# All-nodes stage: the residual rows are added by TensorE in the bank of the turn back, and ScalarE copies the sum out

### Which function is being tuned?

```python
h = jnp.maximum(_layernorm(x, axis=-1), 0.0)
...
gi = out @ Wih + bih
gh = x @ Whh + bhh          # x is h here
ir, iz, i_n = jnp.split(gi, 3, axis=-1)
hr, hz, h_n = jnp.split(gh, 3, axis=-1)
r = jax.nn.sigmoid(ir + hr)
z = jax.nn.sigmoid(iz + hz)
n = jnp.tanh(i_n + r * h_n)
return (1.0 - z) * n + z * x
...
x = x + _L3_gnn_ref(h, ...)
```

### What was edited?

The addition on VectorE is taken out. TensorE's turn back begins with a product of the 125 by 125 identity with the YD rows, 512 columns of float32, into the whole bank; the four turns are then products that add to the bank instead of transposes that write it. The added product doesn't wait for the combined rows of the unit ("d f"), but for the bank to be free. ScalarE copies the bank to the output buffer, in its program behind the copy of the turned rows (`ht`) and the r gate of the next unit, and signals "d o".

```diff
@@ scalar
+                def output(i, n, k):
+                    act.wait_ge(sem("d back"), i + 1)
+                    if not (isinstance(i, int) and i < 2):
+                        act.wait_ge(sem(f"d written {k}"), 32 * n)
+                    nc.scalar.activation(OD[k], rows(PS[0][:])[0:DP], ACT.Copy).then_inc(sem("d o"), 1)
...
                         ht(i + 2, (j + 2) % 4)
                     if unit_exists(i + 1):
                         gate_r(i + 1, 1 - k)
+                    if began(i - 2):
+                        output(i - 2, n - 1, k)
...
+                output(UNITS - 2, UNITS // 2 - 1, 0)
+                output(UNITS - 1, UNITS // 2 - 1, 1)
@@ tensor
-                def back(i, k):
-                    pe.wait_ge(sem("d f"), i + 1)
+                def back(i, k, y):
                     if not (isinstance(i, int) and i == 0):
                         pe.wait_ge(sem("d o"), i)
+                    nc.tensor.matmul(PS[0][0:DP, :], ident[0:DP, 0:DP], y[0:DP].rearrange("p c d -> p (c d)"), start=True, stop=False)
+                    pe.wait_ge(sem("d f"), i + 1)
                     for j in range(4):
-                        ins = nc.tensor.transpose(PS[0][0:DP, j * P:(j + 1) * P], FD1[k][:, j * DP:(j + 1) * DP], ident[:])
+                        ins = nc.tensor.matmul(PS[0][0:DP, j * P:(j + 1) * P], FD1[k][:, j * DP:(j + 1) * DP], ident[:], start=False, stop=(j == 3))
                     ins.then_inc(sem("d back"), 1)
...
-                        back(i - 1, 1 - j % 2)
+                        back(i - 1, 1 - j % 2, YD[(j + 7) % CYCLE])
                 units(pe, body)
-                back(UNITS - 1, 1)
+                back(UNITS - 1, 1, YD[(UNITS - 1) % CYCLE])
@@ vector
-                def output(i, n, k, j):
-                    dve.wait_ge(sem("d back"), i + 1)
-                    if not (isinstance(i, int) and i < 2):
-                        dve.wait_ge(sem(f"d written {k}"), 32 * n)
-                    nc.vector.tensor_tensor(OD[k], rows(PS[0][:])[0:DP], YD[j][0:DP], ALU.add).then_inc(sem("d o"), 1)
...
-                    if began(i - 2):
-                        output(i - 2, n - 1, k, (j + 6) % CYCLE)
...
-                output(UNITS - 2, UNITS // 2 - 1, 0, (UNITS - 2) % CYCLE)
-                output(UNITS - 1, UNITS // 2 - 1, 1, (UNITS - 1) % CYCLE)
```

### What does the profiler show before the change?

How to read it: one execution, slowest core, us unless ns; L and a number is a source line. 1 busy time by engine, 2 the same in 40 slices (tenths; PEclk the granted TensorE clock), 3 DMA queues, 4 the chain that set the end, 5 groups by cost and what they waited for, 6 DMA issues and landing times. The chain is left out here.

```text
span 2757.7 us, 27166 instructions
## 1 busy us (share of the span) xinstructions
PE 1895.1 (69%) x5928; PEld 938.1 (34%) x5928; DVE 1974.4 (72%) x3542; ACT 987.6 (36%) x1677; POOL 1566.5 (57%) x1463
## 2 busy tenths in 40 slices
PE   2459999996666645425563226387777798888885
PEld 1324444443444422212221113144444233333332
DVE  6948777875888845655554758789996677777773
ACT  0000000000211124425452007466665466666663
POOL 3666666774555536657772213266663156578864
PEclk9969999998777767767776558699999799999998
DMA  2124344443222113311111433222232444454451
GB/s 72 26 77 125 118 132 132 121 129 72 48 48 48 44 46 111 114 42 26 25 25 28 132 124 114 76 66 84 83 83 62 124 126 128 129 133 134 134 133 40
DMA packets 154298, 242.29 MB, mean 88 GB/s; under 512 B 45017, under 2 KB 72900, under 8 KB 153381
## 3 DMA queue, kind: packets, MB, share of 16 engines
q1 hardware_dynamic: 111870, 203.58, 24.3%
q0 software_dynamic: 38400, 37.35, 7.6%
q10 hardware_dynamic: 3958, 0.63, 0.1%
HBM read 183.38 MB, written 66.71 MB: 91 GB/s over the span
## 5 line engine op out<-in xcount | busy, mean ns | idle before, releaser
L1148 POOL DMA_INDIRECT G<-ta,ST x400 | 392.2, 981 | 221.0 <-issue 114.5
L1033 PE MATMUL ps<-big,W0S 128*128 128x512 f32 x800 | 354.2, 596 | 7.6 <-DVE big L1073 7.6
L2245 POOL DMA_INDIRECT out_dram<-XG,SCT x200 | 224.3, 1121 | 145.2 <-issue 144.0
L970 POOL DMA_INDIRECT G<-in_x_dram,ST x200 | 198.2, 991 | 88.5 <-issue 64.7
L890 ACT ACTIVATE SQ<-XC 128x512 f32<-128x512 f32 x100 | 62.6, 626 | 516.3 <-DVE XC L885 516.3
L1033 PEld LDWEIGHTS ps<-big,W0S 128*128 128x128 f32 x800 | 149.3, 191 | 178.0 <-issue 170.0
L2238 POOL DMA_INDIRECT XD<-tb,ST x120 | 149.4, 1245 | 97.2 <-ACT ST L1142 62.7
L919 DVE TENSOR_TENSOR_SCAN S<-FL,CR,ps 64x512 f32<-64x512 bf16 x100 | 127.7, 1277 | 91.6 <-PE ps L1056 89.7
L1153 PE MATMUL ps<-ident,H 128*128 128x128 f32 x300 | 59.7, 333 | 187.8 <-DVE H L906 187.8
L72 ACT ACT_TABLE_LOAD x57 | 73.1, 1283 | 319.6 <-PEq L68 315.5
L978 POOL DMA_INDIRECT XG<-in_x_dram,ST x136 | 138.0, 1015 | 77.8 <-issue 46.0
(11 more groups left out here) (454 smaller groups left out, 4986.4 us busy)
## 6 DMA issues: line engine op xcount, KB each, us to landing
ta<-XD SPq DMA_DIRECT2D x50, 256.0 KB
Y<-XD SPq DMA_DIRECT2D x50, 256.0 KB, 2.4
W0S<-ew_d SPq DMA_DIRECT2D x25, 512.0 KB
TY<-rcnt_d SPq DMA_DIRECT2D x25, 512.0 KB
ta<-in_x_dram SPq DMA_DIRECT2D x25, 500.0 KB, 5.6
tb<-in_x_dram SPq DMA_DIRECT2D x25, 500.0 KB, 6.3
G<-in_x_dram SPq DMA_DIRECT2D x50, 224.0 KB
out_dram<-XG SPq DMA_DIRECT2D x50, 224.0 KB
```

The source lines that it names most:

```text
L970: nc.gpsimd.indirect_dma_start(G[k][:, c, :], None, x, bass.IndirectOffsetOnAxis(ap=ST[k][:, 0, c:c + 1], axis=0)).then_inc(sem(f"l0 src l ...
L1033: ins = nc.tensor.matmul(PS[2 + 2 * h + m][:], W0S[:, g, 2 * m:2 * m + 2, :].rearrange("p l o -> p (l o)"), MASKED[h][g], start=(g == 0), ...
L1148: nc.gpsimd.indirect_dma_start(G[k][:, c, :], None, table, bass.IndirectOffsetOnAxis(ap=ST[k][:, 0, c:c + 1], axis=0)).then_inc(sem(f"{nam ...
L2245: nc.gpsimd.indirect_dma_start(out, bass.IndirectOffsetOnAxis(ap=SCT[:, k, c:c + 1], axis=0), ROW[k][:, c, :], None, bounds_check=N - 1, o ...
```

### How long did it take before?

| | before |
|---|---|
| time, median of 3 runs | 2755.61 us (2753.26 to 2757.49) |
| the profiled execution | 2759.34 us, span 2757.7 us |
| TensorE busy over the span | 1895.1 us (69%) |
| VectorE busy | 1974.4 us (72%) |
| ScalarE busy | 987.6 us (36%) |
| GpSimd busy | 1566.5 us (57%) |
| addition L2158, 50 of them | 34.0 us, 680 ns each, first at 1807.9, last at 2134.1 |
| addition to addition, two units on, while GpSimd gathers | 2045.92 to 2059.95 us |
| addition to addition, one unit on, near the end of the stage | 2111.62 to 2117.35 us |
| mean granted TensorE clock | 0.85 over the span; 1.00 in every stretch of 1810 to 2134 us |

### Faster or slower?

The edit cost 0.72% of the run time.

The changed kernel takes 2775.93 us (median, 2774.33 to 2778.17); before, beside it, 2756.77 us. The ratio is 1.0072, 95% interval 1.0059 to 1.0085: slower by 19 us, inside the forecast range and on its side.

The account below looks back on a forecast made before the run. VectorE looked like the limit of the all-nodes stage at 7.0 us a unit, but its addition stood in a wait. ScalarE's copy, +13 us, and TensorE's product, 5 us, summed to +18 us: 2773 us, range 2760 to 2786.

Parts of the forecast that it names:

- The addition stands in VectorE's wait for the squares: All-nodes stage: VectorE waits for ScalarE's squares even without the addition, so nearly nothing of 50 x 0.68 = 34 us comes off.
- The copy costs 0.6 us in each of about 22 units with roots: ScalarE's unbroken chain from r gate to tanh, every second unit: the copy adds 0.6 us, +13 us; elsewhere it hides.
- TensorE's product costs 6 x 0.83 = 5 us in the last units: About six last units, 5.73 us each and bound by TensorE: the two-pass product adds 0.83 us each, 5 us.
- In the steady part TensorE would still end in time at 6.6 us a unit: Steady part of the stage: TensorE with the product needs 5.7 + 0.8 = 6.6 us and still ends in time.
- The later release of the row buffer: Biasing, centring, squares and tanh follow the copy: a loop of about 6.8 us, as long as units without roots, taken as 0.
- The strongest way to faster: Moved biasing no longer stretches VectorE; both kinds of unit shorten to 6.6 us, about 2743 us; chance of faster 0.10.

### Why was the prediction right, and where it was off?

The change makes the kernel slower, 1.0072 (1.0059 to 1.0085), for two reasons, each shown by a run of its own. TensorE's part (the product with the row buffer, and turns that add to the bank) raises the loop of TensorE's program and the tanh from 5.73 to 7.02 us a unit; alone, with VectorE copying the bank out, the kernel took 2768.6 us against 2754.3 before. And ScalarE's copy stands in the unbroken chain of every second unit, those in which ScalarE also takes the roots of the variances: 7.05 to 7.55 us. With the copy moved before the r gate in those units the changed kernel took 2768.2 us, 1.0043 of the kernel before beside it and no longer 1.0072. What was removed from VectorE gave nothing back in this change.

The prediction's steps:

- The addition stands in VectorE's wait for the squares and its 34 us come off nothing: right for the 0.47 of its 0.68 us that a run took away. With the addition cut to an eighth of its columns the kernel took 2755.9 us, the kernel before 2756.1, and the wait for the squares behind it read 0.90 us in place of the work. A busy share of 94% didn't make VectorE the limit of what this operation is worth.
- The copy costs 0.6 us in each of about 22 units with roots, 13 us: right in mechanism, somewhat large. By the timelines it is 0.50 us in 20 such units, 10 us, because the copy starts before the r gate's 0.68 us are over. In the units without roots it hides, as forecast: behind it ScalarE still waits 0.51 us for TensorE.
- TensorE's product costs 6 x 0.83 = 5 us in the last units: the mechanism held, the term was too small. The price is 1.30 us, not 0.83, since the turns were overlooked: as products that add to the bank they take eight passes (1.04 us) where the transposes took four (0.60 us). In the six of the last eight units that took 5.73 us this makes 6 x 1.30 = 7.8 us. Over all eight the loss is 8.75 us (47.97 to 56.72); 8.26 of it came with TensorE's part alone, and the rest is the copy in a unit with roots. The Trainium skill, page "Perfetto Trace Analysis", section "Transposes", says that a logical transposition should be a transpose and not an ordinary matmul; the 0.60 and 1.04 us of this trace agree.
- In the steady part TensorE would still end in time at 6.6 us a unit: wrong. Its loop with the tanh is 7.02 us, and it bounds the units without roots, which went from 6.97 to 7.02 us. That cost little as time lost, some 2 us, but it took away what could have been won there: without the product, and with the copy out of the way, they took 6.25 us. Those with roots are ScalarE's: 7.07 us with the copy out of the way, and 7.05 without the product too.
- The later release of the row buffer makes a loop of about 6.8 us and costs nothing: right. Freed by TensorE instead, earlier, the changed kernel took 2777.6 us, no less. The loop is real: with the copy on ScalarE, the turns as transposes and no product on TensorE (residual rows left out) it set, by the rows, most of the units without roots at 6.85 us. TensorE's 7.02 us lie above it, which the forecast had at 6.6.
- The strongest way to faster, that the moved biasing stretches VectorE less: it can be had, but not in this change, and for one kind of unit only. Without TensorE's product, with the transposes as before and the copy before the r gate everywhere (residual rows left out), the kernel took 2743.5 us. Units without roots fell from 6.97 to 6.25 us; by the rows the biasing met another VectorE operation there, stretched by 0.88 us instead of 1.62. Units with roots stayed at 7.05. The forecast had 0.4 us in both kinds and 5 us of loss, so that its 2743 us came so near is luck. In the changed kernel no operation from normalisation to product is stretched that way any more, but at 7.02 us TensorE's loop is the floor in the units without roots, and nothing of it shows. The Trainium skill, page "SBUF — State Buffer", section "Who interferes with whom", says that a VectorE instruction with two SBUF inputs contends with a GpSimd instruction that reads SBUF; the normalisation at 0.68 us alone and 2.30 us beside the biasing agrees.

The terms added up well partly by luck: 13 + 5 were forecast, and 21.9 us were read over the stage as about 10 in units with roots, 1.8 more in units 3 to 41, 8.75 in the last eight and 1.3 at the start.

Three things stay open. The split of TensorE's 1.30 us into 0.87 for the product and 0.43 for the turns was read from starts in the timeline; neither was run without the other. Nor was the biasing moved by itself, so that the shorter stretch gives the 6.25 us is an argument from the rows, whose 0.74 us fit the 0.72 lost. And the 0.21 us left of the shortened addition were not taken out alone.

### What carries over to other kernels?

Before moving work off a busy engine, look at what its next operation waits for: if that wait would end at the same time without the work, the work is free where it is. Price the receiving engines in the unit where each has no idle time, not on average, and price everything that the move changes in form; here, by the timeline, turning transposes into adding products cost half as much as the product that was the point of the move. TensorE's loop of 5.7 us in units of 7.0 had 1.3 us to give, and the change spent all of it.

### What did the hardware show that was not expected?

With the copy on ScalarE, but without TensorE's product and with the turns still transposes (residual rows left out), TensorE stood 2.25 us waiting for a late tanh, and in 8 of 19 units without roots the clock fell behind such a wait: in one of them the next gates ran at the lower level, 1.2 GHz (mean granted clock 0.53 over 1975.0 to 1978.6 us, a pair of products 2.01 us instead of 1.08). These units took up to 7.79 us against 6.85 in the eleven others, which had the same wait and a clock of 1.00. With the longer TensorE program of the change, which stands less, the clock stayed at 1.00 from 1840 to 2080 us.

How far GpSimd's biasing stretches a VectorE operation depended on when the biasing ended: the operation ended about 0.55 us after the biasing's end in both of the units read (2054.36 + 2.30 = 2056.66 against 2054.82 + 1.28 = 2056.10; 2031.52 + 1.56 = 2033.08 against 2031.21 + 1.33 = 2032.54), whichever operation it was.
